# Reordering GpSimd's work in the token stage, and rotating three banks in the scan stage, of a two-block language model kernel

**Profile.** One profiled execution on the slowest core, in us unless ns is written; L12 is line 12 of the kernel. 1 busy time (PEld: TensorE's weight loads), 2 busy tenths in 40 slices (PEclk: granted clock), 3 DMA queues, 4 the chain that ended last, 5 costly groups with the idle time before them and its releaser, 6 DMA issues. The chain is left out here.

```text
span 1962.8 us, 24961 instructions
## 1 busy us (share of the span) xinstructions
PE 1563.6 (80%) x8006; PEld 1177.6 (60%) x8006; DVE 1223.3 (62%) x2127; ACT 823.2 (42%) x1353; POOL 703.2 (36%) x578
## 2 busy tenths in 40 slices
PE   5999999997568687796775886586888862999997
PEld 3767666764356565675664542264666542888886
DVE  4899989986388998898996631154343333333333
ACT  4444344431469879688782220112221211223222
POOL 6443543443055655665774200000002122233332
PEclk9999999998779999798998797787999985999998
DMA  5424424330000000000000819804900009664222
GB/s 197 175 94 153 161 81 166 131 138 23 34 1 1 1 1 1 2 1 1 1 1 15 298 54 392 333 0 139 293 2 22 14 31 352 209 220 130 39 36 25
DMA packets 59030, 194.77 MB, mean 99 GB/s; under 512 B 9536, under 2 KB 36544, under 8 KB 41696
## 3 DMA queue, kind: packets, MB, share of 16 engines
q1 hardware_dynamic: 49120, 176.69, 24.8%
q0 software_dynamic: 9792, 16.60, 4.1%
HBM read 128.09 MB, written 65.18 MB: 98 GB/s over the span
## 5 line engine op out<-in xcount | busy, mean ns | idle before, releaser
L936 DVE TENSOR_TENSOR_SCAN s_hs<-s_dA,bank 128x512 f32<-128x512 f32 x256 | 300.1, 1203 | 4.0 <-PE bank L653 1.9
L664 PE MATMUL bank<-ident,s_hs 128*128 128x128 f32 x1024 | 170.8, 294 | 60.3 <-DVE s_hs L936 50.2
L653 PE MATMUL bank<-ident,s_w 128*128 128x128 f32 x1024 | 171.9, 295 | 46.7 <-DVE s_hs L936 33.7
L1053 POOL TENSOR_TENSOR s_w<-s_dtxT,s_bc 128x512 f32<-128x512 f32 x128 | 132.8, 1039 | 163.4 <-PE bank L653 158.8
L795 ACT ACTIVATE s_dA<-s_dt,s_neg_a 128x512 f32<-128x512 f32 x256 | 174.1, 713 | 15.9 <-DVE s_hs L936 15.6
L39 PE MATMUL bank<-xT,w_in_high 128*128 128x512 f32 x512 | 168.2, 401 | 15.2 <-DVE acc L408 12.5
L664 PEld LDWEIGHTS bank<-ident,s_hs 128*128 128x128 f32 x1024 | 127.2, 150 | 83.4 <-DVE s_hs L936 64.3
L653 PEld LDWEIGHTS bank<-ident,s_w 128*128 128x128 f32 x1024 | 129.7, 152 | 77.7 <-DVE s_hs L936 41.4
L39 PE MATMUL bank<-s_w,s_xT 128*128 x702 | 171.4, 389 | 2.9 <-DVE s_hh L2334 1.3
L1062 POOL TENSOR_TENSOR s_y<-s_y,s_part 128x512 f32<-128x512 f32 x120 | 154.0, 1284 | 11.8 <-ACT s_part L807 11.8
L408 DVE SCALAR_TENSOR_TENSOR acc<-bank,taps,acc 128x511 f32<-128x511 f32 (+2 forms) x192 | 142.3, 746 | 23.4 <-ACT acc L297 18.9
(11 more groups left out here) (352 smaller groups left out, 3003.0 us busy)
## 6 DMA issues: line engine op xcount, KB each, us to landing
s_w<-expert_parts SPq DMA_DIRECT2D x16, 2176.0 KB, 11.8
s_W<-in_s_W SPq DMA_DIRECT2D x32, 1024.0 KB, 19.2
expert_rows<-s_pad SPq DMA_DIRECT2D x8, 2193.0 KB, 22.7
expert_low<-in_s_w SPq DMA_DIRECT2D x16, 1088.0 KB, 5.1
expert_parts<-expert_high SPq DMA_DIRECT2D x16, 1088.0 KB, 4.1
expert_parts<-expert_low SPq DMA_DIRECT2D x16, 1088.0 KB, 5.7
s_Wg<-in_s_Wg SPq DMA_DIRECT2D x16, 1024.0 KB, 20.9
w_in<-in_W_inT SPq DMA_DIRECT2D x4, 1024.0 KB, 7.1
```

What stands on the lines that cost most here:

```text
L653: mm = pe.transpose(bank[DB[c]][:, t * P:(t + 1) * P], w[:, g % 2, t, c * P:(c + 1) * P], ident[:, :])
L664: mm = pe.transpose(bank[HB[t % 2]][:, c * P:(c + 1) * P], hs[:, g % 2, c, t * P:(t + 1) * P], ident[:, :])
L936: dve.tensor_tensor_scan(hs[:, g % 2, c, :], dA[:, (g * MI + c) % AHEAD, :], bank[DB[c]][:, :], 0.0, ALU.mult, ALU.add).then_inc(hs_ready, 1)
L1053: pool.tensor_tensor(w[:, g % 2, t, :], dtxT[:, b % 2, t, :], bc[:, b % 2, t, g % S:g % S + 1].broadcast_to([P, INNER]), ALU.mult).then_in ...
```

**Starting point.**

| what | value |
|---|---|
| time, median of 3 | 1962.25 us (1960.85 to 1962.84) |
| profiled execution | 1964.57 us, span 1962.8 us |
| TensorE, VectorE, ScalarE, GpSimd busy | 80%, 62%, 42%, 36% of the span |
| token stage, 28 to 450 us: TensorE, VectorE, ScalarE, GpSimd busy | 395.84, 372.49, 186.37, 175.21 of 422 us |
| scan stage, 558 to 1050 us: TensorE, VectorE, ScalarE, GpSimd busy | 377.10, 446.23, 395.80, 307.91 of 492 us |
| granted TensorE clock in these two | 0.98 and 0.92 of full speed |

**Reference program.**

```python
# part 1, token stage: 4 layers
xp = x @ W_in_l.T
x_in, x_gate = jnp.split(xp, 2, axis=-1)
...                                          # causal convolution of 4 taps on x_in
u = _silu(jnp.transpose(xc, (0, 2, 1)))
Bu = u @ WB.T                                # 64 states, h = 0.95 h + 0.05 Bu
y = hs @ WC.T + Dv * u
y = y * _silu(x_gate)
y = y @ Wo.T
z = y + x                                    # then a layer norm of z

# part 2, scan stage: 512 channels x 16 states, 512 steps of time
dA = jnp.exp(dt[..., None] * A[None, None])
dBx = dt[..., None] * Bs[:, :, None, :] * xc[..., None]
def step(h, inp):
    dA_t, dBx_t, C_t = inp
    h = jnp.clip(dA_t * h + dBx_t, -10000.0, 10000.0)
    y = jnp.einsum('bds,bs->bd', h, C_t)
    return (h, y)
```

**Patch.** In the token stage GpSimd makes a piece's low part after the norm's variance and power, where it did so before them. In the scan stage the banks 0 to 2 hold inputs and 3 to 5 hold states, each three in turn; an input is transposed three scans ahead (four before), a state's bank is free again after both users of the block three back; VectorE adds block t one scan later than before; the work put between the scans gets other places q, and TensorE does it after the transposes of its place instead of between them. The clipped path, which runs only when a bound on the state is not met, goes one c at a time.

```diff
@@ token stage, GpSimd
                 if old:
                     gate(n - 2, s, (2, 3))
-                if mid:
-                    at(pool, e_high, n)
-                    pool.tensor_tensor(split[:, (s + 1) % 2, :].bitcast(F32R), split[:, (s + 1) % 2, :], high[:, (s + 1) % 2, :], ALU.subtract).then_inc(e_low, 1)
-                if old:
                     at(pool, var, n - 1)
                     at(pool, rstd_ready, n - 2)
                     pool.tensor_tensor(ve[:, s % 2, :], mv[:, s % 2, :, 1], K["eps"][:, 0:TT], ALU.add).then_inc(veps, 1)
...
                 if mid:
-
+                    at(pool, e_high, n)
+                    pool.tensor_tensor(split[:, (s + 1) % 2, :].bitcast(F32R), split[:, (s + 1) % 2, :], high[:, (s + 1) % 2, :], ALU.subtract).then_inc(e_low, 1)
                     at(pool, o_psum, 2 * n - 4)
                     gate(n - 1, s + 1, (0, 1))
@@ scan stage
-        DB, HB, X6, X7 = (0, 1, 2, 3), (4, 5), 6, 7
+        DB, HB, X6, X7 = 3, 3, 6, 7
+        input_bank = lambda g, c: bank[(g * MI + c) % DB]
+        state_bank = lambda g, t: bank[DB + (g * TT + t) % HB]
@@ TensorE: turn_input, turn_state
-                need(pe, hs_ready, (g - 1) * MI + c + 1)
+                need(pe, hs_ready, g * MI + c - DB + 1)
...
                 if t % 2 == 0:
+                    need(pe, part_ready, 2 * g + t // 2 - 1)
+                else:
                     need(pe, y_added, 2 * g + t // 2)
-                else:
-                    need(pe, part_ready, 2 * g + t // 2)
@@ TensorE: beside (also ScalarE's, VectorE's and GpSimd's, moved alike)
-                if q in (12, 18, 24, 30):
-                    project_x(n, (q - 12) // 6)
-                if q in (13, 19, 25, 31):
-                    project_z(n, (q - 13) // 6)
-                if q == 38:
+                if q in (12, 17, 22, 27):
+                    project_x(n, (q - 12) // 5)
+                if q in (14, 19, 24, 29):
+                    project_z(n, (q - 14) // 5)
+                if q == 36:
                     raw_dt(n, (0, 1))
...
@@ TensorE: the order of one place q
                     if k < MI - 1 and g:
                         turn_state(g - 1, k + 1)
-                    beside(b, q)
                     if k == MI - 1:
                         turn_state(g, 0)
-                    if g + 1 < G:
-                        turn_input(g + 1, k)
+                    ahead = g * MI + k + DB
+                    if ahead < G * MI:
+                        turn_input(ahead // MI, ahead % MI)
+                    beside(b, q)
@@ VectorE: all_states
-                    if not clipped:
-                        scan(g, k)
-                    elif k == 0:
-                        clipped_scans(g)
-                    if g and k % 2 == 0:
-                        add_y(g - 1, k)
+                    (clipped_scan if clipped else scan)(g, k)
+                    if g and k % 2:
+                        add_y(g - 1, k - 1)
                     beside(b, q)
```

More of the change, by code:

```diff
@@ L650, in turn_input @@
                     need(pe, w_act, (g + 1) * 2)
-                need(pe, hs_ready, (g - 1) * MI + c + 1)
+                need(pe, hs_ready, g * MI + c - DB + 1)
                 for t in range(TT):
-                    mm = pe.transpose(bank[DB[c]][:, t * P:(t + 1) * P], w[:, g % 2, t, c * P:(c + 1) * P], ident[:, :])
+                    mm = pe.transpose(input_bank(g, c)[:, t * P:(t + 1) * P], w[:, g % 2, t, c * P:(c + 1) * P], ident[:, :])
                 mm.then_inc(dBx_psum, 1)
@@ L659, in turn_state @@
                 if t % 2 == 0:
+                    need(pe, part_ready, 2 * g + t // 2 - 1)
+                else:
                     need(pe, y_added, 2 * g + t // 2)
-                else:
-                    need(pe, part_ready, 2 * g + t // 2)
                 for c in range(MI):
-                    mm = pe.transpose(bank[HB[t % 2]][:, c * P:(c + 1) * P], hs[:, g % 2, c, t * P:(t + 1) * P], ident[:, :])
+                    mm = pe.transpose(state_bank(g, t)[:, c * P:(c + 1) * P], hs[:, g % 2, c, t * P:(t + 1) * P], ident[:, :])
                 mm.then_inc(hsT_psum, 1)
@@ L693, in beside @@
                 n, before = b + 1, b - 1
[L694 to L697, removed]
+                if before >= 0 and 5 <= q < 9:
+                    turn_y(before, q - 5)
+                if before >= 0 and q in (16, 17):
+                    output(before, q - 16, n * MI + 1 if n < B else n * MI)
                 if before >= 0 and q in (21, 22):
@@ L701, in beside @@
                     return
-                if q == 9:
+                if q == 10:
                     turn_norm(n)
-                if q in (12, 18, 24, 30):
-                    project_x(n, (q - 12) // 6)
-                if q in (13, 19, 25, 31):
-                    project_z(n, (q - 13) // 6)
+                if q in (12, 17, 22, 27):
[3 more added lines that the diff above has]
+                if q == 36:
+                    raw_dt(n, (0, 1))
+                if q == 37:
+                    raw_dt(n, (2, 3))
                 if q == 38:
[L709 to L712, removed]
                     state_factors(n)
@@ L729, in _ @@
             turn_bounds(0)
-            for c in range(MI):
+            for c in range(DB):
                 turn_input(0, c)
@@ L806, in scale_state @@
                     to = part[:, t // 2, :]
-                act.activation(to, bank[HB[1]][:, :], ACT.Copy, scale=bc[:, b % 2, t, S + s:S + s + 1]).then_inc(part_ready, 1)
+                act.activation(to, state_bank(g, t)[:, :], ACT.Copy, scale=bc[:, b % 2, t, S + s:S + s + 1]).then_inc(part_ready, 1)
             def weigh(g, t):
@@ L819, in beside @@
                     return
-                if q == 10:
+                if q == 11:
                     nm.act_copy(act, n)
[L822 to L825, removed]
+                if q in (13, 18, 23, 28):
+                    tap(n, (q - 13) // 5)
+                if q in (15, 20, 25, 30):
+                    take_z(n, (q - 15) // 5)
                 if q == 23:
@@ L828, in beside @@
                     act.preload_act_table_set("natural_log_exp_and_others")
-                if q == 35:
+                if q == 33:
                     silu(n, (2, 3))
                     act.preload_act_table_set("natural_log_exp_and_others")
[L832 to L835, removed]
+                if 38 <= q < 42:
+                    softplus_in(n, q - 38)
+                    softplus_exp(n, q - 38)
+                if q == 42:
                     for m in range(MI):
@@ L935, in scan, with clipped_scan @@
                 need(dve, hsT_psum, (g - 1) * TT)
[L936 to L941, removed]
+                dve.tensor_tensor_scan(hs[:, g % 2, c, :], dA[:, (g * MI + c) % AHEAD, :], input_bank(g, c)[:, :], 0.0, ALU.mult, ALU.add).then_inc(hs_ready, 1)
+            def clipped_scan(g, c):
+                need(dve, dA_ready, g * MI + c + 1)
+                need(dve, dBx_psum, g * MI + c + 1)
                 need(dve, hsT_psum, (g - 1) * TT)
-                for c in range(MI):
-                    dve.tensor_scalar(hs[:, g % 2, c, 0:1], bank[DB[c]][:, 0:1], -LIM, LIM, ALU.max, ALU.min)
+                dve.tensor_scalar(hs[:, g % 2, c, 0:1], input_bank(g, c)[:, 0:1], -LIM, LIM, ALU.max, ALU.min)
                 with dve.Fori(0, T - 1) as i:
                     dve.drain()
-                    for c in range(MI):
-                        dve.scalar_tensor_tensor(step_sum[:, c:c + 1], dA[:, (g * MI + c) % AHEAD, bass.ds(i + 1, 1)], hs[:, g % 2, c, bass.ds(i, 1)],
-                                                 bank[DB[c]][:, bass.ds(i + 1, 1)], ALU.mult, ALU.add)
+                    dve.scalar_tensor_tensor(step_sum[:, c:c + 1], dA[:, (g * MI + c) % AHEAD, bass.ds(i + 1, 1)], hs[:, g % 2, c, bass.ds(i, 1)],
+                                             input_bank(g, c)[:, bass.ds(i + 1, 1)], ALU.mult, ALU.add)
                     dve.drain()
-                    for c in range(MI):
-                        dve.tensor_scalar(hs[:, g % 2, c, bass.ds(i + 1, 1)], step_sum[:, c:c + 1], -LIM, LIM, ALU.max, ALU.min)
-                dve.drain().then_inc(hs_ready, MI)
+                    dve.tensor_scalar(hs[:, g % 2, c, bass.ds(i + 1, 1)], step_sum[:, c:c + 1], -LIM, LIM, ALU.max, ALU.min)
+                dve.drain().then_inc(hs_ready, 1)
             def add_y(g, t):
@@ L958, in add_y @@
                 need(dve, hsT_psum, g * TT + t + 1)
-                factor, state = bc[:, b % 2, t, S + s:S + s + 1], bank[HB[0]][:, :]
+                factor, state = bc[:, b % 2, t, S + s:S + s + 1], state_bank(g, t)[:, :]
                 if s == 0:
@@ L969, in beside @@
                 n, before = b + 1, b - 1
[L970 to L973, removed]
+                if before >= 0 and 7 <= q < 11:
+                    gate_y(before, q - 7)
+                if before >= 0 and q in (18, 23):
+                    residual(before, (q - 18) // 5)
```

(12 more changed lines are left out.)

**Effect.** Run time went down by 1.0%.

The changed kernel takes 1941.93 us (median of 4 runs, 1934.39 to 1947.62) where the kernel before took 1961.6 us (1960.85 to 1962.84) on the same chip: a ratio of 0.9897, 95% interval 0.9853 to 0.9941, that is 19.7 us or 1.0% faster. Its executions differ more among each other than those of before. The profiled one took 1947.62 us (span 1945.8), one of the two longer ones.

What follows compares the result with a forecast made beforehand. Token stage bounded by TensorE (busy 395.84 of 422 us), scan stage by VectorE (446.23 of 492). 1962 - 9 - 22 = 1931 us, range 1912 to 1950 us.

Steps and rivals of the forecast that it cites:

- 9 us for the token stage: Token stage: VectorE freed of the hold-up beside GpSimd's subtraction; 9 us taken, at most 26 us winnable.
- 22 us for the scan stage: Scan stage: later add, products no longer ahead of transposes and third states bank remove most of VectorE's 32.5 us wait; 22 us.
- two steps: Token stage, VectorE: four xg take 5.22 us when started during GpSimd's subtraction, 1.64 us when they come first.
- what returns is near what TensorE had waited: Token stage: z still waits for TensorE's output, so mainly TensorE's 12.5 us wait for the convolution returns; 9 us taken.
- a little: Scan stage: ScalarE, busy 395.80 of 492 us, takes back part of the gain; no separate size given.
- three scans' lead is enough: Scan stage: inputs transposed only three scans ahead still leave two scans of slack; GpSimd can bear the later release.
- The way to the other side: Low part 13 us later, ScalarE waits 3 us in 14 steps, shorter input lead eats scan gain: 2004 us; slower, chance 0.05.

**Why the prediction was right, and where its terms were off.**

The forecast was 1931 us, within 1912 to 1950; 1941.93 us was measured, 19.7 us faster than before. The sum had two terms, 9 us for the token stage and 22 us for the scan stage; the traces show 12.4 and 9.9. The first was too small and the second more than twice too large, and it is the range of 19 us to either side, not the second term, that holds the result.

**The main cause, 12 us of it.** In the token stage GpSimd's subtraction of 128x2176 elements (4.8 us) used to run at the same time as VectorE's operations that take both tensors from SBUF (xg and h, which apply the norm, and hs_parts, made from the states), and these stood still until it ended: xg took 1.11 us on average and up to 4.04 us, after the change 0.49. Together they lost 53 us. The prediction read this from two steps: four xg took 5.22 us where they began inside the subtraction and 1.64 us where they began just ahead of it. The second step was no step without the loss: there the four h behind xg took 6.07 us, where they took 1.67 in the first, so the hold-up had only moved to the next operations. With the subtraction's new place alone the kernel took 1952.37 us against 1964.69, a ratio of 0.9922 (0.9891 to 0.9953). That it is the overlap and not GpSimd's order was shown with the subtraction left ahead of the norm but held until hs_parts was made: 1942.6 us against the same 1964.69. The Trainium skill's page "SBUF — State Buffer", section "Who interferes with whom", says that a VectorE instruction with two SBUF inputs contends with a GpSimd instruction that reads SBUF, and that one with at most one SBUF input, outside certain modes, does not; the same page's section "Summary: rules for kernel authors" says that the second of the two to issue is blocked until the first finishes. The traces agree: a subtraction that began just behind xg took 6.24 us instead of 4.8, and the convolutions, with one input in PSUM, took 747 ns on average over the run after, 746 before, with the subtraction now beside them.

**Right: what returns is near what TensorE had waited, not what VectorE stops losing.** Of 53 us, 9 were forecast, from TensorE's wait of 12.5 us for the convolution; the stage's end came 12.4 us earlier in the trace (old token code ended at 486.6 and 491.0 us in two executions, the new at 474.2 to 479.2 in five, so that single pairs differ by 7 to 17 us). VectorE now waits 34.5 us at z for TensorE's output, where it waited 2.8, and TensorE's wait for the convolution is 0.2 us.

**Mis-sized: the scan stage, 22 us forecast, 9.9 in the trace.** The step read: VectorE sets the pace, its largest wait of 32.5 us is the add to y that stands idle for transposed states, and the third bank for states, the later add and the products put behind the transposes remove most of it. They did (7.0 us are left), but the prediction took a wait that is removed for time that is won. With the scan stage's part of the change alone the kernel took 1950.24 us against 1964.69, and the loop from the first to the last scan was 12.3 us shorter. With the rotating banks and the later add, but the work between the scans at its old places and ahead of the transposes as before, the add's wait was 1.8 us and the loop 495.1 us, as long as before (495.4): VectorE waited 31.4 us, where it had waited 7.3, for taps, state factors, softplus and y, the steps of the neighbouring sequence's chain, which goes from TensorE to ScalarE to VectorE and back at fixed places. With the products behind the transposes as well and only the places old, the loop is 506.9 us; with the new places it is 485.5. So it is the new places that make the other parts pay. The loops of 495.1 and 506.9 us also ran at a granted clock of 0.89 and 0.90 instead of 0.92, with TensorE busy some 6 to 10 us longer; whether the waits lowered the clock or the clock lengthened the waits is open. New places on the old banks were not tried, so how much of the 9.9 us they would give by themselves is open too.

**What the new places gave back.** In the changed kernel VectorE's residual, the addition of a sequence's output to h, waits 8.8 us for output products put only one place ahead of it, and the scans wait 7.8 us more for ScalarE's decays than before. One place more for the residual cut its wait to 0.9 us and the loop to 480.2 us, and the kernel with the whole change and this edit took 1934.31 us against 1965.01 before (0.9855, 0.9831 to 0.988). The prediction had named ScalarE as what takes "a little" back, without a price, and had not looked at the distance between a product and its user, which the diff shows: 16, 17 to 18 instead of 15, 16 to 18. VectorE's own work grew by 3.1 us in the loop: dt, the scans' step sizes made from two SBUF tensors, took 1.06 us each instead of 0.95, and the norm's application 0.72 instead of 0.55, beside GpSimd.

**Right: three scans' lead is enough.** Scans waited 1.9 us for turned inputs before and 1.9 us after.

**The way to the other side did not come about.** The prediction named as its strongest way to a slower kernel that the low part, made later, is stored and its buffer loaded again only as ScalarE wants the next piece of the experts' weights. ScalarE shows no wait for one: a load issued at 246.6 us, with a median of 5.0 us to landing, was wanted at 253.9. But the margin has shrunk to some 2 us; in the same step before, the load was issued at 241.3 us and wanted at 261.7.

**Between the 22 us of the two stages in the traces and the measured 19.7.** The profiled execution gave 6 us back in unchanged code, between 1177 and 1331 us, at a granted clock of 0.79 where the kernel before had 0.83 in the same code. By the granted clock of whole executions, the changed kernel took 1947.62 and 1947.35 us at 0.904 and 0.902, and 1936.52 and 1934.39 us at 0.908. The two parts measured alone took off 12.3 and 14.5 us, which is more than the 19.7 of both together; this is not explained.

**What to carry to other kernels.**

Look for VectorE instructions of one shape with very different durations: where the long ones begin inside a GpSimd instruction and end just after it, move either; beside work with one input in PSUM it cost nothing here. A wait removed from the engine that sets the pace can be worth nothing until the chains that feed it at fixed places are moved along: 32.5 us of wait became 1.8 here and the loop stayed as long. Where an operation then waits for a product put one place ahead of it, try two, which was enough here, and read the waits again after each move. And price a stage by its busier partner: 53 us less on VectorE were 12 us, since TensorE was 94% busy beside it and is what VectorE then waits for.

**What the runs showed of the hardware that was not expected.**

VectorE's tensor_scalar with a single SBUF tensor and two scalar columns was held up beside GpSimd too: the four instructions that apply the norm took 2.98 us beside two of GpSimd's, where the shortest is 0.40 us each. And the same code ran under different granted clocks from execution to execution: 13 executions of the kernel before on one chip took 1957.21 us at a mean of 0.917 up to 1970.81 us at 0.903, which is as much as either half of this change is worth.
